# Attention in two passes: the maxima pass runs 20 tiles ahead instead of 16, and the row of maxima is sent four tiles sooner

## The edit

`LEAD` goes from 16 to 20: the first pass of a group has 20 of its 26 slots done, not 16, when the group before it begins its second pass, and with it the turn of the table moves from the 15th place of a group's list to the 11th. `PUT_AT` goes from 17 to 13, so that ScalarE issues the DMA of the turned row behind the tile numbered 13. The two tables of maxima become one whose innermost axis holds the pair, and a reduction by minimum over that axis takes the place of the elementwise minimum of two tables.

```diff
-    LEAD = 16
-    PUT_AT = 17
+    LEAD = 20
+    PUT_AT = 13
@@
-        mxa = [sb(f"mxa{u}", [P, GH, KT]) for u in range(2)]
-        mxb = [sb(f"mxb{u}", [P, GH, KT]) for u in range(2)]
+        mx = [sb(f"mx{u}", [P, GH, KT, 2]) for u in range(2)]
@@
                     if h < GH:
-                        dve.tensor_reduce(mxa[u][:, h, qt:qt + 1], bank, AX.X, ALU.max, negate=True).then_inc(s_mfree, 1)
+                        dve.tensor_reduce(mx[u][:, h, qt, 0:1], bank, AX.X, ALU.max, negate=True).then_inc(s_mfree, 1)
                     else:
-                        dve.tensor_reduce(mxb[u][:, :, qt], bank.rearrange("p (h k) -> p h k", h=GH),
+                        dve.tensor_reduce(mx[u][:, :, qt, 1], bank.rearrange("p (h k) -> p h k", h=GH),
                                           AX.X, ALU.max, negate=True).then_inc(s_mfree, 1)
                 dve.wait_ge(s_mfree, base + M1)
-                dve.tensor_tensor(nm[u][:], mxa[u][:].rearrange("p h k -> p (h k)"),
-                                  mxb[u][:].rearrange("p h k -> p (h k)"), ALU.min).then_inc(s_nmr, 1)
+                dve.tensor_reduce(nm[u][:], mx[u][:].rearrange("p h k s -> p (h k) s"), AX.X, ALU.min).then_inc(s_nmr, 1)
```

## What the kernel has to compute

```python
Q = (proj(q_weight, WQ, q_bias) * scaling).reshape(bsz, tgt, HEADS, HEAD_DIM)
K = proj(k_weight, WK, k_bias).reshape(bsz, tgt, HEADS, HEAD_DIM)
V = proj(v_weight, WV, v_bias).reshape(bsz, tgt, HEADS, HEAD_DIM)
attn = jnp.einsum('bqhd,bkhd->bhqk', Q, K)
probs = jax.nn.softmax(attn, axis=-1)
ctx = jnp.einsum('bhqk,bkhd->bqhd', probs, V).reshape(bsz * tgt, H)
```

## Baseline

| | |
|---|---|
| median of three runs | 1826.13 us (1821.69 to 1829.0) |
| the profiled execution's own time | 1825.29 us |
| its span in the profile | 1823.5 us |
| TensorE matmul (PE), busy in the span | 1341.7 us, 74% |
| VectorE (DVE), busy | 1309.7 us, 72% |
| ScalarE (ACT), busy | 767.5 us, 42% |
| GpSimd (POOL), busy | 500.1 us, 27% |
| attention: first matmul, last turned table copied | 432.7 us, 1046.7 us |
| 900 to 950 us: PE, DVE, ACT busy | 48.48, 42.32, 36.57 us of 50 |

### Its profile

One profiled execution on the slowest core, in us unless ns is written; L12 is line 12 of the kernel. 1 busy time (PEld: TensorE's weight loads), 2 busy tenths in 40 slices (PEclk: granted clock), 3 DMA queues, 4 the chain that ended last, 5 costly groups with the idle time before them and its releaser, 6 DMA issues. The chain is left out here.

```text
span 1823.5 us, 30220 instructions
## 1 busy us (share of the span) xinstructions
PE 1341.7 (74%) x10126; PEld 766.5 (42%) x10245; DVE 1309.7 (72%) x2158; ACT 767.5 (42%) x1459; POOL 500.1 (27%) x313
## 2 busy tenths in 40 slices
PE   0366117864989999999999941426469999999993
PEld 0335103321334444344444410113457777777772
DVE  7975898996878888788888819999644444444441
ACT  4565001330667777677777740002213333333331
POOL 4000113764134343343300002123113233333321
PEclk9976559785899999999999975667579999999997
DMA  4002002769457767667564443326458887878865
GB/s 146 1 0 84 0 0 78 222 210 210 148 168 200 209 181 210 183 185 209 162 123 77 107 137 82 68 34 177 152 211 283 269 289 258 264 266 289 260 166 138
DMA packets 115662, 294.31 MB, mean 161 GB/s; under 512 B 19772, under 2 KB 54332, under 8 KB 105446
## 3 DMA queue, kind: packets, MB, share of 16 engines
q1 hardware_dynamic: 89262, 205.79, 36.9%
q0 software_dynamic: 25280, 84.95, 17.7%
q10 hardware_dynamic: 1056, 2.79, 0.5%
HBM read 206.39 MB, written 92.16 MB: 164 GB/s over the span
## 5 line engine op out<-in xcount | busy, mean ns | idle before, releaser
L1292 ACT ACTIVATE pT<-p 128x512 f32<-128x512 f32 x800 | 421.6, 607 | 170.8 <-PE p L1194 97.5
L1266 DVE TENSOR_REDUCE mxa<-p 128x1 f32<-128x512 f32 x640 | 409.3, 682 | 99.0 <-PE p L1176 98.8
L1176 PE MATMUL p<-ks,qs 96*128 96x512 bf16 x640 | 253.8, 399 | 34.7 <-DMA vs<-d_v 27.1
L1194 PE MATMUL p<-qs,ks 128*128 128x512 bf16 x560 | 215.2, 384 | 26.3 <-DMA qs<-nmT 13.0
L1212 PE MATMUL p<-pT,vs 128*32 128x128 f32 (+1 forms) x2560 | 207.1, 441 | 1.4 <-ACT pT L1292 1.4
L1812 PE MATMUL p<-x,w 128*128 128x256 bf16 x1728 | 191.6, 273 | 0.0
L1812 PEld LDWEIGHTS p<-x,w 128*128 128x128 bf16 x1728 | 169.1, 98 | 23.4
L1783 POOL DMA_INDIRECT d_acc<-yo,slot_row x54 | 86.5, 1602 | 311.2 <-DMA d_acc<-yo,slot_row 260.6
L1891 DVE SCALAR_TENSOR_TENSOR sg<-p,b,sg 128x256 f32<-128x256 f32 x108 | 52.3, 484 | 118.3 <-ACT sg L1857 118.2
L1212 PEld LDWEIGHTS p<-pT,vs 128*32 128x32 f32 x2560 | 67.0, 109 | 153.2 <-issue 109.9
L1147 POOL CAST xT<-xT 128x2048 bf16<-128x2048 f32 x24 | 45.3, 1887 | 300.7 <-PE p L1212 288.5
(11 more groups left out here) (333 smaller groups left out, 2117.8 us busy)
## 6 DMA issues: line engine op xcount, KB each, us to landing
w<-d_w SPq DMA_DIRECT2D x18, 2048.0 KB, 8.5
d_w<-xT POOLq DMA_DIRECT2D x24, 1024.0 KB, 6.4
shared<-d_w SPq DMA_DIRECT2D x9, 2048.0 KB, 8.3
w<-d_w SPq DMA_DIRECT2D x18, 1024.0 KB, 7.2
xT<-in_w1T POOLq DMA_DIRECT2D x16, 1024.0 KB, 10.6
qs<-d_q SPq DMA_DIRECT2D x192, 80.0 KB, 3.6
ks<-d_k SPq DMA_DIRECT2D x192, 80.0 KB, 3.7
d_v<-xT SPq DMA_DIRECT2D x20, 512.0 KB, 4.4
```

The costliest lines, as they stand in the source:

```text
L1176: mm = pe.matmul(out, qs[u][0:STACK, h, q], ks[u][0:STACK, h, 0:512], start=True, stop=True)
L1194: mm = pe.matmul(out, ks[u][:, h, k], qs[u][:, h, 0:512], start=True, stop=True)
L1266: dve.tensor_reduce(mxa[u][:, h, qt:qt + 1], bank, AX.X, ALU.max, negate=True).then_inc(s_mfree, 1)
L1292: act.activation(dst, ps[:, second_bank(c, s)], ACT.Exp).then_inc(s_p, 1)
```

## Measured

New time over old: 0.997, so close to no change.

| | before | changed |
|---|---|---|
| median of 15 runs, us | 1825.74 (1821.69 to 1830.88) | 1819.73 (1817.53 to 1824.78) |
| ratio, with its 95% interval | | 0.997 (0.996 to 0.9979) |
| profiled execution's own time, us | 1825.29 | 1820.13 |
| its span, us | 1823.5 | 1818.3 |
| TensorE matmul (PE), busy, us | 1341.7 | 1356.3 |

The kernel is 0.3% faster, 6.0 us between the medians, where 14 us were forecast.

What follows compares the result with a forecast made beforehand. The prediction took TensorE to bound the attention stage. Removing nearly every stop for the row gave minus 14 us, the prologue 0, the joining minimum 0 to minus 1: 1826 - 14 = 1812 us, range 1802 to 1823.

Steps and rivals of the forecast that it cites:

- That the time falls: Whole kernel: predicted 1812 us, with chances 0.72 faster, 0.24 within 0.5%, 0.04 slower.
- TensorE bounds the stage: Attention stage: TensorE sets the pace and stops mostly at a group's first second-pass tile, which needs the row of maxima.
- The wait is worth 13 to 18 us: First tile of a group's second pass: waiting for the row costs 13 to 18 us in all; minus 14 us expected.
- Sending four tiles earlier: Row's DMA: send moves from 725.16 to about 722.4 us, some 2.8 us of slack against a longest wait of 2.6.
- the sum: Whole kernel: the terms added up, 1826 - 14 = 1812 us.
- The prologue hides its four tiles: Stage's prologue: four more tiles add 2.4 us, hidden in its 2.99 us wait for the row; 0 us.
- The joining minimum: VectorE's minimum joining the maxima (0.58 us): perhaps 0.2 us shorter, not on the bound; 0 to minus 1 us.
- The strongest way to the other side: VectorE and score banks take over, stops become waits for maxima at later tiles, prologue's 2.4 us shows; about 1828 us.

## Looking back

### Why 14 us were forecast and 6 came

The main cause of the measured outcome: the change removes TensorE's wait at each group's boundary, where the group's second pass needs a row of maxima that a small DMA from ScalarE's queue writes. It takes back about two thirds of the gain because ScalarE now issues this DMA in the middle of a run of five exponentials. A group's second pass has 25 tiles of scores, 0 to 24; ScalarE takes their exponentials, and behind every fifth tile TensorE multiplies five of them by the values. So ScalarE works in runs of five, and the tiles 12 and 17 are last of a run, 13 the first of the next. Over 29 of the 32 groups the stretch of TensorE across the boundary fell from 4.623 to 4.200 us a group, 12.3 us in all. The stretch between value products that now holds the issue rose from 3.429 to 3.800 us; 0.274 us of that, 7.9 us in all, are the issue's. The rest came back in the stretch ahead of it, to which the turn (the transposing of a table of maxima, shorter than a tile of scores) moved. For with the row issued one tile earlier, behind tile 12, the last of its run, the stretch took 3.526 us and the kernel 1812.64 us (ratio to before 0.9923, 0.9904 to 0.9943), against 1819.73 us (0.997, 0.996 to 0.9979) behind tile 13. So the place alone costs 8.6 us by the two ratios.

Point by point:

- That the time falls: right, but by 0.3%, which the prediction would call within 0.5% (chance 0.24) and not faster (0.72). The median lies within 1802 to 1823 us only because the range is wide: the gain was 6 us where 14 were forecast.
- TensorE bounds the stage and stops mostly at a group's first second-pass tile: right. With the row and its wait left out of the kernel before, it took 1808.26 us, ratio 0.99 (0.9876 to 0.9924).
- The wait is worth 13 to 18 us, of which 14 come back: the size was right. It was 14.4 us over 29 groups in the kernel without the row, plus 3.2 us in the prologue, and 12.3 us came back at the boundaries of the changed kernel.
- Sending four tiles earlier gives enough slack, some 2.8 us: it is enough, but the send comes 2.0 us earlier against the first tile. In most groups of the changed kernel the first tile goes 8.0 us after the issue, against 5.9 us in the groups of the kernel before that did not wait; the row's last packet ends at most 7.0 us after the issue, and no wait for the row is left between 470 and 1030 us.
- The step that failed is the sum, which took the moved send for free. It put the send at 722.4 us, into 0.97 us in which ScalarE idles ahead of tile 13, but the change sends behind tile 13, when the next run has begun: in the changed kernel the issue stands at 721.54 us, 0.09 us after that tile's exponential. There its 0.73 us hold back the second exponential by 0.45 us. With three banks of scores TensorE bears about half of that: it waits 0.23 us in the rows of one group, and 0.274 us a group by the means, 7.9 us that the sum has no term for. Behind tile 17, as before, the issue ran beside the last exponential of a run, and was over before the next run had a tile. Behind tile 12, with such a pause after it, the kernel took 1812.64 us, about the 1812 forecast. The rows of the kernel before had both facts: an issue of 0.73 us, and idle time of ScalarE ahead of tile 13's run but none inside it.
- The prologue hides its four tiles: nearly right. The wait there fell from 2.99 to 1.32 us, and the first value products came 0.8 us later, the 1.15 us not counted that the stage itself began later.
- The joining minimum is off the path: right within what the times resolve. Alone it gave a ratio of 1.0009 (0.9993 to 1.0025).
- The strongest way to the other side, by which the stops turn into waits for maxima: wrong. Without the row TensorE's own wait on VectorE was 1.3 us over 560 us, as in the kernel before. Nor is the earlier lead at fault: with it and the row behind tile 12 the two stretches around the turn sum to 7.052 us against 7.063 before. The stretch that loses the turn gets 0.10 us longer, as the turn takes TensorE 0.27 us and a tile 0.38 to 0.39, and the other 0.11 us shorter.

The Trainium skill, "DMA: Bandwidth & Descriptors", section "Issuing engines are not separate DMA queues", says that a DMA started from any engine runs on the same 16 DMA engines, and that the time to initiate it on the sequencer is usually small beside the transfer. The traces agree that it is small beside it, 0.73 us against about 6 us to the end of the row's packets; it was the dearer of the two all the same once the transfer was hidden.

### What to carry to other kernels

When a DMA is issued from an engine that also computes, look where the issue lands in that engine's rhythm: here, behind the last operation before a pause, it delayed nothing, and behind the first of a run it delayed the four that followed. Whether a place lies ahead of an operation or behind it is worth a second look. When a wait for a transfer is to be removed by an earlier start, count two terms, the slack won at the consumer and the issue's time at the new place. Cutting a period at fixed marks, as at the value blocks here, shows gain and loss in different stretches where the total shows only their small difference.

### What the runs showed of the hardware

The row's DMA is 5 KB in 30 packets, and how soon it lands went with what else the DMA engines carried. In the kernel before, the last of its packets ends 5.8 to 7.8 us after the issue from 511 to 880 us, while GpSimd's weight splits load and store, and 1.6 to 3.4 us after it from 930 to 1031 us, when they are done; the DMA engines were busy 0.70 of the time from 511 to 888 us and 0.51 from 930 to 1020 us. No run changes that load alone, so this cause is argued. With the row there so early, the wait at the boundary vanished by itself in the last groups of the kernel before.

The elementwise minimum of two small tables on VectorE waited for GpSimd. In the kernel before, in the timeline around 450 us, on GpSimd

```profile
446.09 4.05 POOL L1149 TENSOR_TENSOR xT<-xT 128x2048 bf16<-128x2048 f32 x1
```

and on VectorE

```profile
448.65 1.52 DVE L1271 TENSOR_TENSOR nm<-mxa,mxb 128x20 f32<-128x20 f32 x1
...
933.06 0.18 DVE L1271 TENSOR_TENSOR nm<-mxa,mxb 128x20 f32<-128x20 f32 x1
```

Both end within 0.03 us of one another (450.14 and 450.17 us), and later, with GpSimd idle, the same minimum takes 0.18 us. Of the 32 minima of this trace the 24 that meet GpSimd's subtraction all end 0.03 to 0.04 us behind it. The reduction that replaces the minimum has one input from SBUF; in the kernel before with the joined tables alone it takes as long beside GpSimd's subtraction as without it:

```profile
605.78 4.07 POOL L1148 TENSOR_TENSOR xT<-xT 128x2048 bf16<-128x2048 f32 x1
...
609.31 0.20 DVE L1270 TENSOR_REDUCE nm<-mx 128x20 f32<-128x40 f32 x1
...
932.12 0.20 DVE L1270 TENSOR_REDUCE nm<-mx 128x20 f32<-128x40 f32 x1
```

The Trainium skill, "SBUF — State Buffer", section "SBUF: two separate sides", says that a VectorE operation with two inputs from SBUF and a GpSimd operation that reads SBUF exclude one another for a whole instruction; these rows agree.
